# A selective-scan block with a gated FFN: six of sixteen states on GpSimd instead of five, and GpSimd no longer waits for VectorE's FP8 conversion

## The chip, the cores and the metric
One core of a Trainium2 chip runs the whole program. The metric is the device time of one execution in microseconds; lower is better. In the text, PE is TensorE, DVE is VectorE, ACT is ScalarE, POOL is GpSimd and SP is SyncE, the queue that issues the loads and stores.

## The reference
The input is x, of 4 batches of 512 positions with 512 features. Its layer norm `xn` goes into two branches, and their results are added to x.

```python
# branch 1: state-space model, DI = 1024 channels, N = 16 states, R = 128
proj = einsum('blh,eh->bel', xn, Win); hs, gate = proj[:, :DI], proj[:, DI:]
hs   = silu(causal_depthwise_conv4(hs) + bconv)
dt_in, Bm, Cm = split(einsum('bdl,pd->blp', hs, Wx), [R, N, N])
dt   = softplus(dt_in @ Wdt.T + bdt)
dA   = exp(-exp(A_log)[:, n] * dt);  dBu = dt * Bm[n] * hs
h_t  = dA_t * h_{t-1} + dBu_t                 # a scan over the 512 positions, per channel and state
y    = sum_n h[n] * Cm[n] + hs * D
out1 = (y * silu(gate)) @ Wout.T
# branch 2: FFN in FP8, 2048 hidden features
act  = gelu(q(xn) @ q(w_gating[0])) * (q(xn) @ q(w_gating[1]))
out2 = q(act) @ q(w_linear)
return x + out1 + out2
```

## The kernel before
The program has two blocks. The first (`block_a`) does the layer norm, the projection of the hidden channels, the convolution and dt, and leaves its results in DRAM. The change doesn't touch it. The second (`block_b`) does the scans, the gate, the FFN and the output projection. All lines that follow are of the second block, unless said otherwise.

**Units.** Channels lie on the 128 partitions and positions along the free axis, so a batch has 8 tiles of channels, k = 0 to 7, and a tile of a batch is a unit: u = 8b + k, 32 in all. A unit runs over the 16 states n. `run_units` writes out the first four units, then loops three times over units k = 4 to 7 and the next batch's k = 0 to 3, then writes out the last four. Every engine has its own list of instructions, in the order of the code, and they meet at semaphores only.

**One state.** ACT makes `da` = exp(neg_a * dt) into one of four PSUM banks (L887); it waits for the state four before to have left its bank. POOL makes `dbu` = (dt * hs) * B (L928), into one of 8 buffers. DVE scans (L985). For most states ("own", `OWN`, 11 of them) the scan's result stays in the `da` bank, and DVE multiplies it with C into `prod` one state later (L954, `times_c`); `prod` has 8 slots. For the states in `POOLED` (1, 4, 7, 9 and 12) the scan writes into `hp` in SBUF, and POOL multiplies that with C (L939), right behind the `dbu` three states later (`POOL_LAG`). PE adds each product, transposed by a matmul with the identity, into the bank `yT` (L1104); own products at their state, pooled ones four states later (`ADDED`).

**Beside the states.** The lists `FFN`, `OUT_B`, `GATE` and `OUT_A_LIN` say after which state of a unit PE does a piece of the FFN (L1062, L1083), of the gate's projection (L1074) and of the output projection (L1026); a piece that begins at -3 is done whole before the unit's first state. In units k = 0 to 4 PE makes FFN tiles and ACT copies them to bf16 (L895, `gate_bf` and `up_bf`). In the unit after, k = 1 to 5, ACT applies the GELU ahead of the `exp` of state `GELU` (L867, with a table load before and after), and DVE, behind the scan and the product of state `GELU_USED`, multiplies the two bf16 tiles (L1000) and clamps the result to FP8 (L1003). Both work on 3 x 512 elements per partition, 4 x 512 in k = 5. POOL waits on the semaphore of L1003 (`act8_ready`) ahead of the `hp` of state `PORT_GIVEN` = 4. ACT takes the sum of the unit before out of PSUM and makes its silu gate at state 6; DVE multiplies them at state 7 (L960). DVE adds the halves of the output projection into `acc` (L966, L972) at the states in `OUT_A_ADDED` and `OUT_B_ADDED`.

Of the kernel before, what the change touches and what calls it, by code (L numbers as in the profile page):

```python
# [44 lines left out]
SLOTS = 4  # L45
WINS = 4
DTS = 4
SWITCH, GATED, GELU = 6, 7, 1
DBUS = 8
POOLED = (1, 4, 7, 9, 12)  # L50
POOL_LAG, PE_LAG = 3, 4
HPS = 5
Y, M = len(POOLED), N - len(POOLED)
OWN = tuple(n for n in range(N) if n not in POOLED)
PRODS = 8
ADDED = {n: [m for m in POOLED if min(m + PE_LAG, N - 1) == n] for n in range(N)}


# [3 lines left out]
HIDS = (3, 3, 3, 3, 4)  # L62
FFN_UNITS, MOST = len(HIDS), max(HIDS)
FFN, FFN_COPIED = (5, 5, 5, 5, 4), (10, 10, 10, 10, 8)
OUT_B, OUT_B_ADDED = (11, -3, -3, -3), (15, 5, 5, 5)
GATE = (12, 11, 11, 11, 12, 12, 12, 10)
OUT_A_LIN = {4: (), 5: (("out_a", 0, -3), ("lin", 0, 8), ("out_a", 1, 10)),
             6: (("out_a", 2, -3), ("lin", 1, 5), ("lin", 2, 9)), 7: (("out_a", 3, -3), ("lin", 3, 6))}
MADE = {group[:2]: k for k in OUT_A_LIN for group in OUT_A_LIN[k]}
OUT_A_ADDED = {(5, 5): 0, (5, 15): 1, (6, 4): 2, (7, 4): 3}  # L70
LIN_COPIED = {(5, 15): 0, (6, 12): 1, (6, 15): 2, (7, 13): 3}
GELU_USED, PORT_GIVEN = 4, 4
BACK = 4


# [548 lines left out]
def block_b(nc, xT, win_gate, wout, outT, ident, neg_a, ahead, dram):  # L624
# [10 lines left out]
    with ExitStack() as ctx:  # L635
# [23 lines left out]
        dbu = sb("dbu", [P, DBUS, L])  # L659
        prod = sb("prod", [P, PRODS, L])  # L660
        hp = sb("hp", [P, HPS, L])
        gate_bf = sb("gate_bf", [P, MOST, L], BF16)
# [26 lines left out]
        act_bf_ready, act8_ready = sem("act_bf_ready"), sem("act8_ready")  # L689
# [4 lines left out]
        waited = sem("waited_b")  # L694
# [20 lines left out]
        def state_left(u, n):  # L715

            if n in POOLED:
                return scanned, u * N + n + 1
# [22 lines left out]
        def _(sp):  # L741
# [53 lines left out]
            def loads(b, k, opening):  # L795
                u = b * KU + k
                last_batch = isinstance(b, int) and not opening
                if not (opening and k == 0) and not (last_batch and k == KU - 1):

                    wait(da_ready, u * N)  # L800
                    wait(dbu_ready, u * N)
                    wait(prod_used, u * M - M + 1 + PRODS)
                    load_unit(u + 1, (k + 1) % 2)
# [48 lines left out]
        def _(act):  # L852
            def sum_of(u, k):

                act.wait_ge(hp_used, u * Y + Y + HPS)
                nc.scalar.activation(y_t[:, :], yT[k % 2][:, :], ACT.Copy).then_inc(y_t_ready, 1)
# [53 lines left out]
        @block.gpsimd  # L910
        def _(pool):
            def body(b, k, opening):
                u = b * KU + k
                for n in range(N):

                    if n == 0:
                        pool.wait_ge(unit_loaded[k % 2], unit_loads(b, k))
                    if k == 0 and n % NS == 0:

                        if n >= G_AHEAD * NS:  # L920
                            pool.wait_ge(b_loaded[n // NS], b * 16 + 16)
                        elif not opening:
                            pool.wait_ge(b_loaded[n // NS], b * 16)
                        elif n == 0:
                            pool.wait_ge(b_head_loaded, 16 * (B - 1))
                    if not (opening and k == 0 and n < DBUS):
                        pool.wait_ge(scanned, u * N + n - DBUS + 1)
                    nc.gpsimd.tensor_tensor(dbu[:, n % DBUS, :], unit[:, k % 2, 1, :], b_all[n // NS][:, n % NS, :], ALU.mult).then_inc(dbu_ready, 1)  # L928
                    m = n - POOL_LAG
                    if m in POOLED:  # L930

                        i = POOLED.index(m)
                        if 1 <= k <= FFN_UNITS and m == PORT_GIVEN:
                            pool.wait_ge(act8_ready, b * FFN_UNITS + k)
                            pool.sem_inc(waited, 1)
                        pool.wait_ge(scanned, u * N + m + 1)
                        if k == 0 and (m % NS == 0 or m - 1 not in POOLED):
                            pool.wait_ge(c_loaded[m // NS], b * 16 + 16)
                        nc.gpsimd.tensor_tensor(hp[:, i % HPS, :], hp[:, i % HPS, :], c_all[m // NS][:, m % NS, :], ALU.mult).then_inc(hp_ready, 1)  # L939

            run_units(pool, body)

        @block.vector
        def _(dve):
            def times_c(b, k, n):

                u = b * KU + k
                r = OWN.index(n)
                slot = (k * M + r) % PRODS
                dve.wait_ge(scanned, u * N + n + 1)  # L950
                dve.wait_ge(prod_used, u * M + r + 1)
                if k == 0 and (n % NS == 0 or n - 1 not in OWN):
                    dve.wait_ge(c_loaded[n // NS], b * 16 + 16)
                nc.vector.tensor_tensor(prod[:, slot, :], da[n % SLOTS][:, :], c_all[n // NS][:, n % NS, :], ALU.mult).then_inc(prod_ready, 1)  # L954

            def gated(u, k):

                dve.wait_ge(back_mm, u + 1)
                dve.wait_ge(sg_ready, u + 1)
                nc.vector.tensor_tensor(y2[:, k, :], yT[k % 2][:, :], sg[:, :], ALU.mult).then_inc(y2_ready, 1)  # L960

            def add_first_half(b, h):

                dve.wait_ge(acc_loaded[h], b * 16 + 16)
                dve.wait_ge(out_a_mm, b * HT + h + 1)
                nc.vector.tensor_tensor(acc[:, h, :], mm[plan[(MADE["out_a", h], "out_a", h)][0]][:, :], acc[:, h, :],  # L966
                                        ALU.add).then_inc(out_a_added, 1)

            def add_second_half(b, h, bank):
                dve.wait_ge(out_b_mm, b * HT + h + 1 + HT)  # L970
                dve.wait_ge(out_a_added, b * HT + h + 1)
                nc.vector.tensor_tensor(acc[:, h, :], bank[:, :], acc[:, h, :], ALU.add).then_inc(out_b_added, 1)  # L972

            def body(b, k, opening):
                u = b * KU + k
                first = opening and k == 0
                for n in range(N):
                    dve.wait_ge(da_ready, u * N + n + 1)
                    dve.wait_ge(dbu_ready, u * N + n + 1)
                    state = da[n % SLOTS][:, :]  # L980
                    if n in POOLED:
                        i = POOLED.index(n)
                        dve.wait_ge(hp_used, u * Y + i + 1)
                        state = hp[:, i % HPS, :]
                    nc.vector.tensor_tensor_scan(state, da[n % SLOTS][:, :], dbu[:, n % DBUS, :], 0.0,  # L985
                                                 ALU.mult, ALU.add).then_inc(scanned, 1)

                    if n > 0 and n - 1 in OWN:
                        times_c(b, k, n - 1)
                    elif n == 0 and k > 0:  # L990
                        times_c(b, k - 1, N - 1)
                    elif n == 0 and not opening:
                        times_c(b - 1, KU - 1, N - 1)
                    if k < HT and n == OUT_B_ADDED[k] and not opening:
                        add_second_half(b - 1, k, mm[plan[(k, "out_b", k)][0]])
                    if 1 <= k <= FFN_UNITS and n == GELU_USED:

                        tiles = gate_bf[:, 0:HIDS[k - 1], :]
                        dve.wait_ge(gelu_ready, b * FFN_UNITS + k)
                        nc.vector.tensor_tensor(tiles, tiles, up_bf[:, 0:HIDS[k - 1], :], ALU.mult).then_inc(act_bf_ready, 1)  # L1000
                        dve.wait_ge(act_bf_ready, b * FFN_UNITS + k)
                        dve.sem_inc(waited, 1)
                        nc.vector.tensor_scalar(act8[:, sum(HIDS[:k - 1]):sum(HIDS[:k]), :].bitcast(FP8), gate_bf[:, 0:HIDS[k - 1], :],  # L1003
                                                FP8_MAX, -FP8_MAX, ALU.min, ALU.max, saturate=False).then_inc(act8_ready, 1)
                    if n == GATED and not first:
                        gated(u - 1, (k - 1) % KU)
                    if (k, n) in OUT_A_ADDED:
                        add_first_half(b, OUT_A_ADDED[k, n])

            run_units(dve, body)  # L1010
            times_c(B - 1, KU - 1, N - 1)
            gated(B * KU - 1, KU - 1)
            for h in range(HT):
                add_second_half(B - 1, h, last_banks[h])

        @block.tensor
        def _(pe):
# [90 lines left out]
            def body(b, k, opening):  # L1108
# [12 lines left out]
                for n, pieces in enumerate(after):  # L1121
# [5 lines left out]
                    for m in ADDED[n]:  # L1127
                        i = POOLED.index(m)
                        pe.wait_ge(hp_ready, u * Y + i + 1)
                        add_state(k, hp[:, i % HPS, :], i == Y - 1).then_inc(hp_used, 1)  # L1130
                    if n == BACK and not first:
# [3 lines left out]

            pe.sem_inc(prod_used, PRODS)
            pe.sem_inc(hp_used, HPS)
            pe.sem_inc(out_b_mm, HT)
# [57 lines left out]
```

## Time and profile before

| | |
|---|---|
| time, median of 3 runs | 1155.15 us (1154.45 to 1157.29) |
| profiled execution: its time, its span | 1155.15 us, 1153.4 us |
| DVE busy, share of the span | 1043.4 us, 90% |
| PE busy | 929.4 us, 81% |
| POOL busy | 926.8 us, 80% |
| ACT busy | 784.4 us, 68% |
| second block | from 243.6 us to the end |

The span is what the profile covers, from the first instruction to the last; the execution's own time is 1.75 us longer. An engine's busy time counts its compute instructions, not its waits and not the issue of transfers. Successive instructions of an engine overlap by some 0.08 us, so in the timeline the distance from start to start says what one costs, and the duration is a little longer.

### The profile page before, as it was taken

To read this page: it belongs to the slowest core of one execution; us is meant where nothing else is said; L and a number is where in the kernel's file an instruction comes from. 1 tells how busy PE (TensorE), PEld (TensorE's weight loads), DVE (VectorE), ACT (ScalarE), POOL (GpSimd) and SP (SyncE) were. 2 spreads that over 40 slices of the span, in tenths; PEclk is the share of its full clock that TensorE was granted. 3 is DMA by queue.
4 is the path that set the end of the run, shared out by engine and by line. 5 is a ranking of instruction groups with operands and counts; after the bars stand their busy time and mean duration, and the time that the engine had idled before them with its cause. 6 is when DMAs were issued, how large, how long until landed. Compare 5 with 4: busy or idle time off the path is not lost.

```text
span 1153.4 us, 17056 instructions
## 1 busy us (share of the span) xinstructions
PE 929.4 (81%) x4304; PEld 573.9 (50%) x4304; DVE 1043.4 (90%) x1237; ACT 784.4 (68%) x1117; POOL 926.8 (80%) x751
## 2 busy tenths in 40 slices
PE   4979788846778799888877988887879797787988
PEld 3646465423444455454544544544545454454554
DVE  6958778479999999999999999999999999999994
ACT  4778887557777755767686557777856677777551
POOL 4333435289999999989989999998989989999992
PEclk9989999879888899889988999998989899989999
DMA  7566767883111216522202183321112932212100
GB/s 275 207 230 221 264 227 269 310 330 139 51 55 38 82 38 223 207 93 76 84 22 83 59 288 128 125 74 58 58 53 79 319 109 69 74 55 74 38 1 37
DMA packets 53188, 150.53 MB, mean 131 GB/s; under 512 B 5729, under 2 KB 14049, under 8 KB 50017
## 3 DMA queue, kind: packets, MB, share of 16 engines
q1 hardware_dynamic: 53088, 149.41, 37.2%
q8 instruction: 38, 0.62, 0.2%
q14 instruction: 62, 0.50, 0.1%
HBM read 111.37 MB, written 38.01 MB: 130 GB/s over the span
## 4 chain that ended last, share of the span: by engine, by line
POOL 38%; DVE 15%; issue 14%; PE 5%; ACT 5%; POOLq 1%; DVEq 1%; ACTq 0%
POOL dbu L928 29%; POOL hp L939 9%; DVE da L985 4%; DVE prod L954 4%; DVE hp L985 3%; DVE gate_bf L1000 2%; DVE act L1003 2%; PE yT L1104 1%; PE mm L1026 1%; PE mm L1062 1%; ACT da L887 1%; ACT gate_bf L867 1%; ACT L868 1%; ACT L867 1%; PE da L1026 1%
## 5 line engine op out<-in xcount | busy, mean ns | idle before, releaser
L887 ACT ACTIVATE da<-unit,neg_a 128x512 f32<-128x512 f32 x512 | 340.4, 684 | 269.4 <-DVE prod L954 259.8
L928 POOL TENSOR_TENSOR dbu<-unit,b_head 128x512 f32<-128x512 f32 x384 | 478.9, 1285 | 8.3 <-issue 3.7
L985 DVE TENSOR_TENSOR_SCAN da<-da,dbu 128x512 f32<-128x512 f32 x352 | 417.8, 1215 | 12.3 <-POOL dbu L928 6.7
L1104 PE MATMUL yT<-ident,prod 128*128 128x128 f32 x1408 | 237.9, 299 | 155.3 <-DVE prod L954 154.6
L1104 PEld LDWEIGHTS yT<-ident,prod 128*128 128x128 f32 x1408 | 176.5, 152 | 284.5 <-DVE prod L954 244.6
L939 POOL TENSOR_TENSOR hp<-hp,c_head 128x512 f32<-128x512 f32 x128 | 164.1, 1282 | 54.9 <-DVE act L1003 46.5
L985 DVE TENSOR_TENSOR_SCAN hp<-da,dbu 128x512 f32<-128x512 f32 x160 | 193.0, 1206 | 8.1 <-ACT da L887 8.1
L954 DVE TENSOR_TENSOR prod<-da,c_head 128x512 f32<-128x512 f32 x256 | 170.4, 666 | 0.0
L928 POOL TENSOR_TENSOR dbu<-unit,b_all 128x512 f32<-128x512 f32 x128 | 160.7, 1285 | 0.0
L1062 PE MATMUL mm<-xn_b,w_sb 128*128 128x512 fp8e4 x512 | 148.6, 426 | 3.3 <-ACT gate_bf L895 2.4
L1074 PE MATMUL mm<-xnT_b,wgate 128*128 128x512 f32 x256 | 127.9, 597 | 1.8 <-ACT gate_bf L895 1.7
L1026 PE MATMUL mm<-y,wout_sb 128*128 128x512 f32 x240 | 111.9, 594 | 0.6 <-ACT gate_bf L895 0.6
L1104 PE MATMUL yT<-ident,hp 128*128 128x128 f32 x640 | 104.5, 290 | 0.0
L286 POOL TENSOR_TENSOR hs_lo<-hs,hs_hi 128x512 fp32r<-128x512 f32 x32 | 43.5, 1362 | 70.3 <-ACT hs_hi L465 70.3
L289 POOL TENSOR_TENSOR dt_du<-dt_du,hs 128x512 f32<-128x512 f32 x32 | 41.1, 1285 | 54.9 <-DVE dt_du L405 54.6
L1062 PEld LDWEIGHTS mm<-xn_b,w_sb 128*128 128x128 fp8e4 x512 | 53.7, 108 | 60.1 <-issue 30.0
L1104 PEld LDWEIGHTS yT<-ident,hp 128*128 128x128 f32 x640 | 82.1, 150 | 0.0
L350 DVE SCALAR_TENSOR_TENSOR conv<-proj,cols_sb,conv 128x511 f32<-128x511 f32 (+2 forms) x96 | 71.4, 747 | 7.8 <-ACT conv L446 5.4
L1083 PE MATMUL mm<-act,w_sb 128*128 128x512 fp8e4 x256 | 68.4, 403 | 0.0
L954 DVE TENSOR_TENSOR prod<-da,c_all 128x512 f32<-128x512 f32 x96 | 64.3, 670 | 0.0
L520 PE MATMUL proj<-xnT_lo,win_hi 128*128 128x512 f32 x128 | 55.5, 433 | 8.8 <-ACT xnT L427 5.2
L1026 PEld LDWEIGHTS mm<-y,wout_sb 128*128 128x128 f32 x240 | 42.9, 190 | 39.1 <-issue 36.7
(107 smaller groups left out, 1252.4 us busy)
## 6 DMA issues: line engine op xcount, KB each, us to landing
unit<-unit_d SPq DMA_DIRECT2D x32, 768.0 KB, 4.3
unit_d<-dt_du SPq DMA_DIRECT2D x32, 512.0 KB, 2.7
wf<-in_wffn SPq DMA_DIRECT2D x12, 1024.0 KB, 6.1
c_head<-bc_d SPq DMA_DIRECT2D x24, 512.0 KB, 5.3
b_head<-bc_d SPq DMA_DIRECT2D x18, 512.0 KB, 5.2
unit_d<-hsd SPq DMA_DIRECT2D x32, 256.0 KB, 4.6
w_sb<-w_d SPq DMA_DIRECT2D x64, 128.0 KB, 3.3
wgate<-in_win_gate SPq DMA_DIRECT2D x32, 256.0 KB, 2.6
```

Source lines behind the costliest of these rows:

```text
L350: ins = nc.vector.scalar_tensor_tensor(out=conv[:, k % 2, back:L], in0=proj[k % 3][:, 0:L - back], scalar=cols_sb[:, k, C_TAP + TAPS - 1 - ...
L520: nc.tensor.matmul(bank, hi, low, start=start, stop=False)
L887: nc.scalar.activation(da[n % SLOTS][:, :], unit[:, k % 2, 0, :], ACT.Exp, scale=neg_a[:, k, n:n + 1]).then_inc(da_ready, 1)
L928: nc.gpsimd.tensor_tensor(dbu[:, n % DBUS, :], unit[:, k % 2, 1, :], b_all[n // NS][:, n % NS, :], ALU.mult).then_inc(dbu_ready, 1)
L939: nc.gpsimd.tensor_tensor(hp[:, i % HPS, :], hp[:, i % HPS, :], c_all[m // NS][:, m % NS, :], ALU.mult).then_inc(hp_ready, 1)
L954: nc.vector.tensor_tensor(prod[:, slot, :], da[n % SLOTS][:, :], c_all[n // NS][:, n % NS, :], ALU.mult).then_inc(prod_ready, 1)
L985: nc.vector.tensor_tensor_scan(state, da[n % SLOTS][:, :], dbu[:, n % DBUS, :], 0.0, ALU.mult, ALU.add).then_inc(scanned, 1)
L1026: return nc.tensor.matmul(bank[:, :], wout_sb[:, c, h * P:(h + 1) * P], y2[:, c, :], start=(c == first), stop=(c == KU // 2 - 1))
L1062: ins = nc.tensor.matmul(bank[:, :], wffn[:, k % 2, j, f, s, :].bitcast(FP8), xn8[:, f, :].bitcast(FP8), start=(f == 0), stop=(f == HT - 1))
L1074: ins = nc.tensor.matmul(bank[:, :], wgate[:, k % 2, c * P:(c + 1) * P], xnT[:, c, :], start=(c == 0), stop=(c == 3))
L1083: ins = nc.tensor.matmul(bank[:, :], wlin[:, i, h * P:(h + 1) * P].bitcast(FP8), act8[:, i, :].bitcast(FP8), start=(i == 0), stop=(i == HI ...
L1104: ins = nc.tensor.matmul(yT[k % 2][:, t * P:(t + 1) * P], product[:, t * P:(t + 1) * P], ident[:, :], start=False, stop=last, is_transpose ...
```

## The change
One more state is pooled: `POOLED` becomes (0, 2, 5, 7, 10, 12), with six `hp` buffers instead of five and five `prod` slots instead of eight. POOL's wait on `act8_ready` and the constant `PORT_GIVEN` go. DVE's two operations on the FFN tiles, which stood together behind state 4, are split: L1000 stays behind state 4, L1003 goes behind state 5. ACT's GELU moves from ahead of the second `exp` of a unit to ahead of the third. Four of DVE's adds move by one state (n = 5 to 4).

```diff
-SWITCH, GATED, GELU = 6, 7, 1
+SWITCH, GATED, GELU = 6, 7, 2
-POOLED = (1, 4, 7, 9, 12)
+POOLED = (0, 2, 5, 7, 10, 12)
-HPS = 5
+HPS = 6
-PRODS = 8
+PRODS = 5
-OUT_B, OUT_B_ADDED = (11, -3, -3, -3), (15, 5, 5, 5)
+OUT_B, OUT_B_ADDED = (11, -3, -3, -3), (15, 4, 4, 4)
-OUT_A_ADDED = {(5, 5): 0, (5, 15): 1, (6, 4): 2, (7, 4): 3}
+OUT_A_ADDED = {(5, 4): 0, (5, 15): 1, (6, 4): 2, (7, 4): 3}
-GELU_USED, PORT_GIVEN = 4, 4
+GELU_USED = (4, 4, 4, 4, 4)
...
                     if m in POOLED:
 
                         i = POOLED.index(m)
-                        if 1 <= k <= FFN_UNITS and m == PORT_GIVEN:
-                            pool.wait_ge(act8_ready, b * FFN_UNITS + k)
-                            pool.sem_inc(waited, 1)
                         pool.wait_ge(scanned, u * N + m + 1)
...
-                    if 1 <= k <= FFN_UNITS and n == GELU_USED:
+                    if 1 <= k <= FFN_UNITS and n == GELU_USED[k - 1]:
 
                         tiles = gate_bf[:, 0:HIDS[k - 1], :]
                         dve.wait_ge(gelu_ready, b * FFN_UNITS + k)
                         nc.vector.tensor_tensor(tiles, tiles, up_bf[:, 0:HIDS[k - 1], :], ALU.mult).then_inc(act_bf_ready, 1)
+                    if 1 <= k <= FFN_UNITS and n == GELU_USED[k - 1] + 1:
+
                         dve.wait_ge(act_bf_ready, b * FFN_UNITS + k)
                         dve.sem_inc(waited, 1)
                         nc.vector.tensor_scalar(act8[:, sum(HIDS[:k - 1]):sum(HIDS[:k]), :].bitcast(FP8), gate_bf[:, 0:HIDS[k - 1], :],
```

## Rows read from the trace of the kernel before

**Rows 1.** The page's busy times, and the busy time of each engine in two stretches.
```profile
PE 929.4 (81%) x4304; PEld 573.9 (50%) x4304; DVE 1043.4 (90%) x1237; ACT 784.4 (68%) x1117; POOL 926.8 (80%) x751
...
core 0: us, PE busy (x) PEld busy (x) DVE busy (x) ACT busy (x) POOL busy (x), PEclk, DMA share, GB/s
0.00:240.00 240.00, 189.04 (x704) 123.68 (x704) 176.77 (x269) 175.83 (x273) 99.56 (x79) 0.96 0.71 254
240.00:1154.00 914.00, 740.34 (x3600) 450.21 (x3600) 866.60 (x968) 608.55 (x844) 827.27 (x673) 0.91 0.29 98
```

**Rows 2.** Waits of POOL and DVE, 240 to 1154: total us, times, longest.
```profile
POOL hp L939 <- DVE act L1003: 46.5, 20, 2.7
POOL hp L939 <- DVE hp L985: 8.4, 7, 2.2
...
POOL dbu L928 <- DVE da L985: 1.1, 2, 0.6
...
DVE hp L985 <- ACT da L887: 8.1, 14, 0.9
...
DVE act L1003 <- DVE gate_bf L1000: 2.5, 16, 0.2
```

**Rows 3.** Timeline of POOL, unit k=7 of batch 0: start, length, xcount.
```profile
435.97 6.20 POOL L928 TENSOR_TENSOR dbu<-unit,b_head 128x512 f32<-128x512 f32 x5
...
461.77 2.52 POOL L928 TENSOR_TENSOR dbu<-unit,b_head 128x512 f32<-128x512 f32 x2
```

**Rows 4.** Timeline of DVE, the same unit.
```profile
438.94 1.22 DVE L985 TENSOR_TENSOR_SCAN da<-da,dbu 128x512 f32<-128x512 f32 x1
...
459.44 0.66 DVE L954 TENSOR_TENSOR prod<-da,c_head 128x512 f32<-128x512 f32 x1
460.02 2.34 DVE L985 TENSOR_TENSOR_SCAN da<-da,dbu 128x512 f32<-128x512 f32 x2
...
464.58 1.22 DVE L985 TENSOR_TENSOR_SCAN da<-da,dbu 128x512 f32<-128x512 f32 x1
```

**Rows 5.** Timeline of POOL and of DVE, 278 to 283 (k=1, batch 0).
```profile
277.94 2.51 POOL L928 TENSOR_TENSOR dbu<-unit,b_head 128x512 f32<-128x512 f32 x2
...
278.72 2.55 DVE L1000 TENSOR_TENSOR gate_bf<-gate_bf,up_bf 128x1536 bf16<-128x1536 bf16 x1
```

**Rows 6.** Timeline of DVE, 500 to 504 (k=1, batch 1).
```profile
500.95 0.94 DVE L1000 TENSOR_TENSOR gate_bf<-gate_bf,up_bf 128x1536 bf16<-128x1536 bf16 x1
502.06 0.96 DVE L1003 TENSOR_SCALAR act<-gate_bf 128x1536 fp8e4<-128x1536 bf16 x1 [0.15 <-DVE gate_bf L1000]
502.93 1.22 DVE L985 TENSOR_TENSOR_SCAN da<-da,dbu 128x512 f32<-128x512 f32 x1
```

**Rows 7.** Timelines of DVE and of POOL in the first block, 16 to 19.
```profile
16.06 1.75 DVE L333 TENSOR_TENSOR xnT_lo<-xnT,xnT_hi 128x512 fp32r<-128x512 f32 x1
...
15.81 1.45 POOL L277 TENSOR_TENSOR win_lo<-win_rest,win_hi 128x512 fp32r<-128x512 f32 x1
...
17.22 1.71 POOL L277 TENSOR_TENSOR win_lo<-win_rest,win_hi 128x512 fp32r<-128x512 f32 x1
```

**Rows 8.** Durations of L277 on POOL, ns, min/median/max.
```profile
L277 POOL TENSOR_TENSOR win_lo<-unit,win_hi x4: 1275/1414/1467, 13.1 to 26.1; 128x512 fp32r<-128x512 f32 x4
```

**Rows 9.** Timelines of DVE and of POOL, 55 to 59, first block.
```profile
56.72 1.36 DVE L384 TENSOR_SCALAR w<-wf 128x2048 fp8e4<-128x2048 f32 x1
...
55.71 1.27 POOL L286 TENSOR_TENSOR hs_lo<-hs,hs_hi 128x512 fp32r<-128x512 f32 x1 [1.19 <-ACT hs_hi L465]
```

**Rows 10.** Durations of L384 on DVE, ns, min/median/max.
```profile
L384 DVE TENSOR_SCALAR w<-wf x12: 1216/1228/2327, 32.5 to 215.6; 128x2048 fp8e4<-128x2048 f32 x12
```

**Rows 11.** Groups of instructions, 240 to 1154: xcount, busy us, mean ns, idle before.
```profile
L1000 DVE TENSOR_TENSOR gate_bf<-gate_bf,up_bf 128x2048 bf16<-128x2048 bf16 x4 | 4.9, 1226 | 0.0
L1003 DVE TENSOR_SCALAR act<-gate_bf 128x2048 fp8e4<-128x2048 bf16 x4 | 4.9, 1226 | 0.6 <-DVE gate_bf L1000 0.5
```

**Rows 12.** Timeline of the end, POOL's and DVE's last.
```profile
1129.23 1.31 POOL L939 TENSOR_TENSOR hp<-hp,c_all 128x512 f32<-128x512 f32 x1
...
1132.67 1.26 DVE L954 TENSOR_TENSOR prod<-da,c_all 128x512 f32<-128x512 f32 x2
```

**Rows 13.** Timeline of ACT around the GELU of u = 10.
```profile
517.27 0.68 ACT L887 ACTIVATE da<-unit,neg_a 128x512 f32<-128x512 f32 x1
517.97 1.28 ACT L867 ACT_TABLE_LOAD   x1
...
522.06 1.91 ACT L887 ACTIVATE da<-unit,neg_a 128x512 f32<-128x512 f32 x3
```

**Rows 14.** Timeline of PE, 637 to 644 (k=6, batch 1).
```profile
640.93 3.60 PE L1026 MATMUL mm<-y,wout_sb 128*128 128x512 f32 x8
```

## The prediction, made before the changed kernel had run
> **What bounds the kernel now.** I read the page first: VectorE (DVE) is busy 90% of the span, GpSimd (POOL) 80%, TensorE 81%, ScalarE 68% [rows 1]. A share over the whole span hides that the two blocks of the program differ, so I took the busy time of each engine in two stretches. The change touches only the second block, which runs from 243.6 us to the end; there DVE is busy 867 of 914 us and POOL 827 [rows 1]. Next the waits of that stretch, by engine [rows 2]. POOL's idle time has one large entry, 46.5 us in 20 pieces, before `hp` L939 and ended by `act` L1003: that is the explicit wait on `act8_ready`, once in each unit with k = 1 to 5 (20 units). The rest of POOL's waits for DVE are 8.4 and 1.1 us. DVE's own waits are small and scattered. Last I read single units in the timeline. Unit k=7 of the first batch has no FFN work on DVE, and both engines run through it without a pause: POOL's first `dbu` starts at 435.97 and the next unit's at 461.77, so 25.80 us for its 21 operations, 1.229 us each [rows 3]; DVE's first scan starts at 438.94 and the next unit's at 464.58, so 25.64 us [rows 4]. So the kernel is balanced: in such a unit both engines are the bound, and POOL is the slower one by 0.16 us. Where k = 1 to 5, DVE has two bf16/FP8 operations more (L1000, L1003) and POOL stands still for them.
>
> **Five states become six on POOL.** Each unit gets one more POOL multiplication and one product fewer on DVE. POOL goes from 21 to 22 operations: 32 units x 1.229 us = +39.3 us of POOL time. Since POOL already has no pause in k=6 and 7, nothing there hides it; for k = 1 to 5 it could only go where the wait was. DVE saves one start-to-start pitch of a product, 0.59 us (459.44 to 460.02 in [rows 4]): 32 x 0.59 = 18.9 us. A unit like k=7 then asks 25.05 us of DVE and 22 x 1.229 = 27.03 us of POOL, so POOL is the bound there by 2 us.
>
> **The wait on `act8_ready` goes.** That gives POOL back 46.5 us [rows 2]. What is queued behind it is all of POOL. Of the 9.5 us in which POOL waited for scans I take all as gone too, since DVE has less to do per unit; the other end is that none goes.
>
> **What takes its place.** POOL now issues straight through DVE's L1000 and L1003. In the kernel before, L1000 never runs beside POOL: at 278.72 it is issued while a `dbu` runs, another `dbu` follows, and it ends 0.82 us after that second one ended (277.94 + 2.51 = 280.45; 278.72 + 2.55 = 281.27) [rows 5]. With POOL idle it takes 0.94 us and L1003 0.96 us [rows 6]. So L1000 needs something that POOL's multiplication holds. Does POOL wait in turn? The second block can't show it, as POOL stops there by hand, but the first can. At 16.06 a DVE subtraction with two SBUF operands waits for the POOL subtraction that ends at 17.26, then holds POOL off until 17.81, that is 0.55 us; POOL's next one, from 17.22, takes 1.71 us [rows 7] against 1.275 undisturbed [rows 8]: POOL loses 0.43, the hold less 0.12 us. L384, a clamp to FP8 like L1003, also waits for POOL: it ends 1.10 us after POOL's operation ended at 56.98 [rows 9], where its shortest is 1.22 [rows 10], so 0.12 to 0.13 us of such an operation lie ahead of the hold.
> Holds are then 0.82 us for L1000 and 0.96 - 0.13 = 0.83 for L1003 at 1536 elements, and about 1.09 and 1.10 at 2048 (k=5; both take 1.23 there, [rows 11]). Less 0.12 each, POOL loses 1.41 us in 16 units and 1.95 in 4: 22.6 + 7.8 = 30.4 us. The bounds: nothing (if only DVE gives way), and the whole operation, 20 units of 1.9 to 2.5 us, 40 us. I take 30.4, from the rows that show POOL's side.
> The Trainium skill states for this pair (SBUF — State Buffer, section "Who interferes with whom") that a DVE instruction with two SBUF inputs, or in a 2-port mode, and a GpSimd instruction that reads SBUF take the shared ports as a lock for the whole instruction, and the other fully blocks. The trace agrees on both sides in the first block, but POOL's loss is 0.12 us less than the hold. By the rule's whole instruction the sum below would come out some 10 us higher, an estimate from that page.
>
> **Sum on POOL.** +39.3 - 46.5 - 9.5 + 30.4 = +13.7 us. POOL's last operation ended at 1130.5 us (1129.23 + 1.31) and would end at 1144.2. DVE's last product ended at 1133.9, 3.4 us behind POOL [rows 12]; with POOL as the bound the last scan starts when the last `dbu` is done, one `hp` (1.23) before POOL's end, so the last product ends at about -1.23 + 1.12 + 0.67 = 0.5 us after it: the tail gets 2.9 us shorter. The rest of the tail (transposes, the final projection, four adds) isn't touched. Span: 1153.4 + 13.7 - 2.9 = 1164.2.
>
> **Is DVE then really hidden?** In units k = 1 to 4 POOL needs 27.03 + 1.41 = 28.4 us. DVE needs 25.05, plus the two operations, which cost 1.83 us back to back (500.95 to 502.93 less the 0.15 us wait between them, [rows 6]), plus a wait for the running POOL operation before each, 0 to 1.23 us: 26.9 to 29.3, in the mean 28.1. So DVE is nearly as long, and its lateness is bounded: POOL's `hp` of state m stands three `dbu` behind and waits for that scan, so POOL feels a DVE that is more than some 2.5 us late. Then there is the GELU. It moves from before the second `exp` to before the third, and ScalarE needs 5.4 us from the start of the `exp` before it to the end of the one behind (517.27 to 517.97 + 4.09 + 0.69, [rows 13]). Its start waits for product 13; from there DVE reaches the third scan after three scans and two products, 3 x 1.12 + 2 x 0.59 = 4.5 us. So DVE loses up to 0.9 us in these units, against 8.1 us in 14 pieces at the second scan now [rows 2]. If DVE is ever the later of the two in k = 1 to 5, this adds 0 to 0.5 us a unit, 0 to 10 in all; as the mean favours POOL I take 2 us.
>
> **The edits at nothing.** `PRODS` 8 to 5: a slot comes round after five products and at least as many scans, 9 us, and TensorE's longest stretch of other work between states in the units that I read is 3.6 us [rows 14]; uncovered it would be a DVE wait of that difference. `HPS` 6 keeps one slot per pooled state, and each is reused a unit (25 us) later. Splitting L1003 off behind the next scan removes the 0.15 us wait between the pair (2.5 us in all, [rows 2]) on DVE, which isn't the bound, and makes two separate meetings with POOL instead of one, already counted. Nothing waits early for `act8`: `lin` comes in k >= 5, and ScalarE's next write of `gate_bf` (L895) stands at n = 8 or 10: at n = 8 (k = 4) it may wait for L1003, while DVE still has the scans 6 to 8 ahead, 3.4 us. The moves of the adds from n = 5 or 15 to 4: 0.6 us each wherever they stand; TensorE has made those banks before the unit's first state (first piece -3). SP's queue gets no new issue, and POOL issues no DMA.
>
> **Against the median.** The profiled run took 1155.15 us, 1.75 more than its span, and that is also the median. 1164.2 + 1.75 + 2 = 1168 us, 1.1% slower.
>
> **Rivals.**
> (a) *POOL isn't held off.* If `dbu` goes on under L1000 and L1003, the 30.4 us vanish: POOL changes by -16.7 and ends at 1113.8, DVE by -18.9 and ends at 1115, and the kernel takes 1155.15 - 19 = 1136 us. For: in the second block only DVE is ever seen waiting. Against: rows 7 to 10 show POOL's operation stretched. This decides from a loss of under 0.8 us a unit (16.7 / 20). Chance 0.15.
> (b) *Only one of the two holds POOL off.* Half of 30.4: 1168 - 15 = 1153, hardly a change. Chance 0.10.
> (c) *POOL goes first at a boundary.* At 278.72 the DVE operation had waited 1.7 us and a later `dbu` still started before it [rows 5]; in the first block DVE got in at the first boundary [rows 7]. If each of the 40 loses one boundary more, DVE needs 28.1 + 2.46 = 30.6 us against POOL's 28.4, 2.1 x 20 = 42 us more, less some 2.5 us of lateness made good per batch in k = 6, 7, 0: 1168 + 32 = 1200. The same page of the Trainium skill says that whoever issues first gets the pair; the row at 278.72 disagrees, the one at 16.06 agrees. Chance 0.12.
> (d) *DVE gets in only when POOL stops at a semaphore.* POOL then runs three to five operations on, until an `hp` waits for a scan behind the stuck operation: by hand some 3.8 and 3.1 us more per unit, 33.8 against 28.2 us now, about 1155 + 110 = 1265. Chance 0.03.
>
> **How the numbers follow.** The forecast has 0.60 and its own range is 1160 to 1180 (POOL's block between 25 and 40 us, DVE's lateness 0 to 10). From 1136 to 1190 all is held but most of (c), (d) and a little below (a): under 2 in 10 left out. A measurement of this kernel tells 0.3% (3.5 us) from no change. Slower: most of the forecast, (c), (d): 0.71. Faster: (a) and half of (b): 0.20. The same: 0.09.
>
> **What would show it.** POOL's idle before `hp` L939 for L1003 at zero, and POOL busy over 93% of the second block. `dbu` or `hp` operations of 1.9 to 2.4 us, 40 of them, beside 1.28 for the rest; none of them would be (a). L1000 and L1003 between 0.94 and 2.2 us; over 2.5 us speaks for (c). Units k=7, 6 and 0 at 27.0 us where now 25.6; DVE waiting for `dbu` L928 at many scans, in the place of ScalarE waiting for DVE. Units k = 1 to 4 near 28.5. The forecast is wrong if POOL's time under DVE's two operations isn't lost, or if DVE, not POOL, ends the units k = 1 to 5.

## The result, and the profile after

The changed kernel takes 1200.2 us (1196.7 to 1201.6) against 1154.8 us: a ratio of 1.0392, with a 95% interval of 1.0372 to 1.0411. The prediction said slower, and by 13 us; it is slower by 45. The profiled execution took 1195.9 us, its span is 1194.1 us. Repeated runs of the changed kernel lie between 1196 and 1204 us, those of the kernel before, over all rounds, between 1153 and 1161; one run of it that took 3943 us is left out as slow.

The page's busy times and the shares of the chain that ended last, of the changed kernel, and below them the shares in the kernel before:

```profile
PE 939.8 (79%) x4294; PEld 580.9 (49%) x4304; DVE 1070.6 (90%) x1205; ACT 786.1 (66%) x1117; POOL 987.8 (83%) x783
...
POOL 56%; issue 15%; DVE 4%; PE 2%; ACT 1%; POOLq 1%; DVEq 0%
...
POOL 38%; DVE 15%; issue 14%; PE 5%; ACT 5%; POOLq 1%; DVEq 1%; ACTq 0%
```

POOL is busy 61 us longer than in [rows 1], and its share of the chain went from 38% to 56%. Its waits and the ones of DVE for ACT, total us, times, longest, answer to [rows 2]:

```profile
POOL hp L936 <- DVE hp L982: 35.3, 37, 2.9
POOL dbu L928 <- issue: 5.8, 2, 2.9
...
POOL dbu L928 <- DVE da L982: 2.0, 2, 1.1
...
DVE hp L982 <- ACT da L887: 16.7, 15, 1.5
```

The wait on `act8_ready` is gone with its 46.5 us, but POOL's waits for scans, which the prediction put at zero, went from 9.5 to 37.3 us. A unit without FFN work does what was forecast; POOL's first `dbu` of unit k=7, and of the unit behind it, as in [rows 3]:

```profile
444.88 1.31 POOL L928 TENSOR_TENSOR dbu<-unit,b_head 128x512 f32<-128x512 f32 x1
...
471.92 1.32 POOL L928 TENSOR_TENSOR dbu<-unit,b_head 128x512 f32<-128x512 f32 x1
```

That is 27.04 us for 22 operations. The miss is in the units k = 1 to 4, which take 30.1 us of POOL in the mean (28.8 to 31.4) where 28.4 were forecast. The durations of DVE's two FFN operations (min/median/max, ns; L997 was L1000, L1002 was L1003) show what is new:

```profile
L997 DVE TENSOR_TENSOR gate_bf<-gate_bf,up_bf x20: 1090/2334/4711, 277.9 to 1099.6; 128x1536 bf16<-128x1536 bf16 x16, 128x2048 bf16<-128x2048 bf16 x4
...
L1002 DVE TENSOR_SCALAR act<-gate_bf x20: 1534/1662/1929, 284.2 to 1103.5; 128x1536 fp8e4<-128x1536 bf16 x16, 128x2048 fp8e4<-128x2048 bf16 x4
```

And this is how it comes about, in the timelines of POOL and of DVE in unit k=2 of batch 1:

```profile
540.08 2.52 POOL L928 TENSOR_TENSOR dbu<-unit,b_head 128x512 f32<-128x512 f32 x2
544.63 1.27 POOL L936 TENSOR_TENSOR hp<-hp,c_head 128x512 f32<-128x512 f32 x1 [2.02 <-DVE hp L982]
545.86 3.22 POOL L928 TENSOR_TENSOR dbu<-unit,b_head 128x512 f32<-128x512 f32 x2
...
541.08 2.33 DVE L997 TENSOR_TENSOR gate_bf<-gate_bf,up_bf 128x1536 bf16<-128x1536 bf16 x1
543.34 1.21 DVE L982 TENSOR_TENSOR_SCAN hp<-da,dbu 128x512 f32<-128x512 f32 x1
544.47 0.66 DVE L951 TENSOR_TENSOR prod<-da,c_head 128x512 f32<-128x512 f32 x1
545.05 1.66 DVE L1002 TENSOR_SCALAR act<-gate_bf 128x1536 fp8e4<-128x1536 bf16 x1
```

L997 is issued at 541.08 while the `dbu` of state 7 runs. That one ends at 541.4, but L997 doesn't get its turn: the `dbu` of state 8 goes first and ends at 542.6. Then POOL has nothing it may do: its next operation is the `hp` of state 5, and the scan of state 5 stands behind L997 on DVE. Only now L997 runs; it ends at 543.41, 0.81 us after POOL. Scan 5 follows, and POOL starts at 544.63, after 2.02 us of idling. L1002 goes as forecast: it waits for the running `hp`, gets in at that boundary (where one POOL operation ends and the next would begin), and stretches the next `dbu` (two of them take 3.22 us, not 2.52).

Of the 20 L997, 13 had to wait until POOL stood still, and 7 got in at the first boundary. The longest, 4.71 us at 277.9, let three later `dbu` go first. Here it was two, behind the one that ran (the timelines of DVE and of POOL in unit k=5, batch 1):

```profile
631.82 4.48 DVE L997 TENSOR_TENSOR gate_bf<-gate_bf,up_bf 128x2048 bf16<-128x2048 bf16 x1
...
631.51 3.70 POOL L928 TENSOR_TENSOR dbu<-unit,b_head 128x512 f32<-128x512 f32 x3
```

All 20 L1002 got in at the first boundary.

What goes with it, in this trace and those of eleven other runs, is how long POOL has run since it last stood idle, be it for 0.02 us. I count the meetings in which one of these DVE operations was issued while a POOL operation ran and POOL's next one followed without a pause. If POOL had run at most 8 operations since its last stop, the DVE operation got in at the first boundary in 159 meetings of 159. After 12 to 14 operations it did in 22 of 61, after 15 and more in none of 66; other numbers didn't occur. In the changed kernel alone these are 22 of 22, 5 of 12 and 0 of 6. At 541.08 POOL had run 13 operations since its last stop; at 545.05 its running `hp` was the first behind a stop. This is read from traces: no run varied it alone, and why it should matter isn't shown.

**The ledger of POOL**, changed against before: operations +39.3, the wait on `act8_ready` -46.5, waits for scans +27.8, stretched operations +20.6 (27 of them longer than 1.4 us, their length over 1.283 us summed), the loop's own pauses +2.1. That is +43.3 us; it begins 2.3 us earlier and ends at 1172.6 in place of 1130.5, +42.1, so 1 us is left open. The tail behind POOL is 21.5 us, 1.4 shorter.

### The profile page after: what moved, and what is told of

It reads as the page before. It is cut to its first block, busy times and chain, and to the rows that moved or that the text cites. A ratio compares the mean times of both kernels' runs of the same rounds, so it can differ in the third digit from the quotient of the medians.

```text
span 1194.1 us, 17013 instructions
## 1 busy us (share of the span) xinstructions
PE 939.8 (79%) x4294; PEld 580.9 (49%) x4304; DVE 1070.6 (90%) x1205; ACT 786.1 (66%) x1117; POOL 987.8 (83%) x783
## 4 chain that ended last, share of the span: by engine, by line
POOL 56%; issue 15%; DVE 4%; PE 2%; ACT 1%; POOLq 1%; DVEq 0%
POOL dbu L928 43%; POOL hp L936 13%; DVE gate_bf L997 1%; DVE hp L982 1%; DVE da L982 1%; PE mm L1025 1%; DVE prod L951 1%; PE da L1025 1%; POOLq L927 0%; PE yT L1103 0%; POOLq L933 0%; ACT gate_bf L867 0%; ACT da L887 0%; ACT L868 0%; ACT L867 0%
## 5 line engine op out<-in xcount | busy, mean ns | idle before, releaser
L928 POOL TENSOR_TENSOR dbu<-unit,b_head 128x512 f32<-128x512 f32 x384 | 501.3, 1338 | 11.3 <-issue 5.8
L982 DVE TENSOR_TENSOR_SCAN da<-da,dbu 128x512 f32<-128x512 f32 x320 | 383.1, 1218 | 10.8 <-POOL dbu L928 7.8
L1103 PE MATMUL yT<-ident,prod 128*128 128x128 f32 x1280 | 222.2, 302 | 186.0 <-DVE prod L951 184.7
L1103 PEld LDWEIGHTS yT<-ident,prod 128*128 128x128 f32 x1280 | 158.1, 152 | 312.8 <-DVE prod L951 283.8
L982 DVE TENSOR_TENSOR_SCAN hp<-da,dbu 128x512 f32<-128x512 f32 x192 | 231.8, 1207 | 30.3 <-ACT da L887 16.7
L936 POOL TENSOR_TENSOR hp<-hp,c_head 128x512 f32<-128x512 f32 x160 | 205.3, 1283 | 35.6 <-DVE hp L982 35.3
L1061 PE MATMUL mm<-xn_b,w_sb 128*128 128x512 fp8e4 x512 | 145.2, 425 | 6.2 <-ACT gate_bf L895 5.9
L951 DVE TENSOR_TENSOR prod<-da,c_head 128x512 f32<-128x512 f32 x224 | 149.3, 667 | 0.0
L1103 PE MATMUL yT<-ident,hp 128*128 128x128 f32 x768 | 129.3, 296 | 0.0
L1103 PEld LDWEIGHTS yT<-ident,hp 128*128 128x128 f32 x768 | 102.3, 155 | 0.0
```

The lines of the kernel that those rows point to most:

```text
L1061: ins = nc.tensor.matmul(bank[:, :], wffn[:, k % 2, j, f, s, :].bitcast(FP8), xn8[:, f, :].bitcast(FP8), start=(f == 0), stop=(f == HT - 1))
L1103: ins = nc.tensor.matmul(yT[k % 2][:, t * P:(t + 1) * P], product[:, t * P:(t + 1) * P], ident[:, :], start=False, stop=last, is_transpose ...
```

## The experiments

Each edit is against the kernel named in its line. The two DVE operations are L997 and L1002 unless said otherwise; an edit above them moves their lines. Times are medians with their ratio to the kernel before, run beside them on the same chip.

| kernel | us | ratio (95%) |
|---|---|---|
| before, without the wait (b_nowait) | 1194.4 | 1.0342 (1.0307 to 1.0378) |
| changed, wait at state 2 (a_wait) | 1207.4 | 1.0452 (1.0408 to 1.0496) |
| changed, wait at state 8 (a_wait8) | 1177.8 | 1.0196 (1.0178 to 1.0214) |
| changed, tiny product (a_tiny) | 1184.0 | 1.0251 (1.0218 to 1.0283) |
| changed, tiny product and clamp (a_none) | 1165.3 | 1.0086 (1.0064 to 1.0108) |
| changed, clamp in the product's place (a_clamp2) | 1199.8 | 1.0380 (1.0346 to 1.0415) |
| changed, both one state later (a_pos5) | 1220.6 | 1.0540 (1.0513 to 1.0566) |
| changed, both side by side (a_adj) | 1204.3 | 1.0410 (1.0389 to 1.0430) |
| changed, GELU earlier (a_gelu1) | 1201.4 | 1.0416 (1.0394 to 1.0438) |
| before, GELU later (b_gelu2) | 1154.3 | 0.9989 (0.9972 to 1.0006) |
| before, fewer slots (b_bufs4) | 1156.3 | 1.0010 (0.9995 to 1.0025) |
| before, one operation for two (b_one) | 1150.5 | 0.9957 (0.9940 to 0.9975) |

### Taking the wait away alone

```diff
-                        if 1 <= k <= FFN_UNITS and m == PORT_GIVEN:
-                            pool.wait_ge(act8_ready, b * FFN_UNITS + k)
-                            pool.sem_inc(waited, 1)
```


> The kernel before with POOL's wait on act8_ready taken away and nothing else (five pooled states, L1000 and L1003 side by side). Theory P (port turns): without the wait POOL doesn't pause, and DVE's bf16 product (L1000 of before) must let several dbu go first until POOL stops at a semaphore; it then takes 2.5 to 4.5 us in most units where it took 1.19 in the mean, and the kernel takes 1180 to 1205 us. Theory R (the sixth state alone costs, POOL has no time for it): the wait was idle time, DVE was the bound beside it, and the kernel takes 1148 to 1158 us.

1194.4 us, within theory P's bounds: with five pooled states as before, the missing wait alone costs 39 us. Theory R falls. But only the first unit went as theory P said (7.4 us for the product), so its number is right in part by luck. The timelines of DVE and of POOL in unit k=1 of batch 1 (the clamp is L1000 here):

```profile
508.07 2.04 DVE L997 TENSOR_TENSOR gate_bf<-gate_bf,up_bf 128x1536 bf16<-128x1536 bf16 x1
510.26 1.78 DVE L1000 TENSOR_SCALAR act<-gate_bf 128x1536 fp8e4<-128x1536 bf16 x1 [0.15 <-DVE gate_bf L997]
511.97 1.22 DVE L982 TENSOR_TENSOR_SCAN da<-da,dbu 128x512 f32<-128x512 f32 x1
...
508.01 1.28 POOL L936 TENSOR_TENSOR hp<-hp,c_head 128x512 f32<-128x512 f32 x1
509.24 3.92 POOL L928 TENSOR_TENSOR dbu<-unit,b_head 128x512 f32<-128x512 f32 x2
```

Here the product comes just behind the start of an `hp`, waits 1.23 us for it, and gets in at the first boundary, as does the clamp, which waits for a stretched `dbu`. The pair takes 508.07 to 511.97 = 3.90 us of DVE, where it took 1.98 in POOL's pause [rows 6]. Over all 20 units, from each start to the next operation's, the two take 84.7 us of DVE where they took 45.5: 39.2 us more, as much as the whole loss. POOL got nothing for it:

```profile
POOL hp L936 <- DVE hp L982: 68.3, 43, 6.0
```

It waited 46.5 us for `act8` and 8.4 for scans before. So even without a lost turn, two operations that each wait for a running POOL operation cost DVE 39 us, where POOL was to gain 46.5.

### Putting the wait back, with six pooled states

```diff
+                        if 1 <= k <= FFN_UNITS and m == 2:
+                            pool.wait_ge(act8_ready, b * FFN_UNITS + k)
+                            pool.sem_inc(waited, 1)
...
-                    if 1 <= k <= FFN_UNITS and n == GELU_USED[k - 1] + 1:
+                    if 1 <= k <= FFN_UNITS and n == GELU_USED[k - 1]:
```


> The changed kernel with POOL's wait on act8_ready put back (ahead of the hp of state 2) and the two DVE operations side by side again; six pooled states stay. Theory P: DVE's product runs in POOL's pause and takes 0.95 to 1.5 us; what is left is POOL's 39 us for the sixth state less the waits for scans: 1175 to 1187 us. Theory R: the pause comes on top of the 39 us, 1200 to 1225 us.

1207.4 us, the rival's number, and my theory's missed. POOL waits 77.8 us for the clamp, 3.9 us a unit, since its pause comes after the `dbu` of state 5 and DVE isn't there yet. Whether that was the place or the sixth state, the next one tells; the wait moved to the `dbu` of state 8, and the pair behind state 5:

```diff
+                    if 1 <= k <= FFN_UNITS and n == 8:
+                        pool.wait_ge(act8_ready, b * FFN_UNITS + k)
+                        pool.sem_inc(waited, 1)
                     if not (opening and k == 0 and n < DBUS):
...
-GELU_USED = (4, 4, 4, 4, 4)
+GELU_USED = (5, 5, 5, 5, 5)
...
-                    if 1 <= k <= FFN_UNITS and n == GELU_USED[k - 1] + 1:
+                    if 1 <= k <= FFN_UNITS and n == GELU_USED[k - 1]:
```


> The changed kernel with POOL's wait on act8_ready put back, but ahead of the dbu of state 8, and DVE's pair side by side behind state 5, so that DVE reaches the pair as POOL reaches its pause; in a_wait POOL stood still 3.9 us a unit, as its pause came too early. Theory: POOL's pause falls to 2.0 to 2.6 us in 20 units, POOL is the bound, and the sum of the prediction with the wait kept is 1155 + 39.3 - 9.5 - 2.9 = 1182: 1177 to 1190 us. Rival (six states cost more than POOL's 39 us, wherever the pause is): 1198 us or more.

1177.8 us, 22 us faster than the changed kernel though it waits. POOL's waits:

```profile
POOL dbu L931 <- DVE act L1005: 46.3, 20, 2.9
```

The timeline of DVE with a pair in that pause (k=1, batch 1; here L1000 and L1005):

```profile
511.74 0.95 DVE L1000 TENSOR_TENSOR gate_bf<-gate_bf,up_bf 128x1536 bf16<-128x1536 bf16 x1
512.84 0.96 DVE L1005 TENSOR_SCALAR act<-gate_bf 128x1536 fp8e4<-128x1536 bf16 x1 [0.15 <-DVE gate_bf L1000]
```

POOL has no wait for a scan left. Counted in this order, the 45 us come in two halves: 22.6 us for the sixth state on POOL (the sum gives 39.3 - 9.5 - 2.9 = 27), and 22.4 us for the two operations meeting POOL unplanned. The order matters: with five pooled states the wait was worth 39 us (b_nowait), and 22.6 and 39 would make 62, not 45. Of the two places for the wait this is the better one, and still 2% behind the kernel before.

### How much of it is the operations' length

```diff
-                        nc.vector.tensor_tensor(tiles, tiles, up_bf[:, 0:HIDS[k - 1], :], ALU.mult).then_inc(act_bf_ready, 1)
+                        nc.vector.tensor_tensor(tiles[:, :, 0:8], tiles[:, :, 0:8], up_bf[:, 0:HIDS[k - 1], 0:8], ALU.mult).then_inc(act_bf_ready, 1)
```


> The changed kernel with DVE's bf16 product made on 8 of each 512 positions only, so the product with the up branch is left out for the rest. Its data time falls from 0.81 us to almost nothing, its operands stay two SBUF tiles. Theory P: what it costs is the wait for a turn, not its length: it still takes 1 to 3.5 us in most units, and the time falls by no more than 20 x 0.8 = 16 us, to 1184 to 1195 us. Rival H (the hold is what costs): it takes 0.1 to 1.3 us, POOL no longer waits for the scan of state 5, and the kernel takes 1150 to 1165 us.

1184.0 us, 16 us less than the changed kernel, about the 0.81 us that the product had lasted once it ran, in each of 20 units. The timelines of DVE and of POOL, unit k=3, batch 1:

```profile
567.93 1.53 DVE L997 TENSOR_TENSOR gate_bf<-gate_bf,up_bf 128x24 bf16<-128x24 bf16 x1
...
566.93 2.50 POOL L928 TENSOR_TENSOR dbu<-unit,b_head 128x512 f32<-128x512 f32 x2
570.67 1.27 POOL L936 TENSOR_TENSOR hp<-hp,c_head 128x512 f32<-128x512 f32 x1 [1.24 <-DVE hp L982]
```

A product of 24 elements a partition takes 1.53 us; it ends only when POOL has stopped, at 569.4. POOL still stands still for scan 5. With the clamp made tiny as well (and the FP8 tile set to zero once at the start, 1.76 us):

```diff
-                        nc.vector.tensor_scalar(act8[:, sum(HIDS[:k - 1]):sum(HIDS[:k]), :].bitcast(FP8), gate_bf[:, 0:HIDS[k - 1], :],
+                        nc.vector.tensor_scalar(act8[:, sum(HIDS[:k - 1]):sum(HIDS[:k]), 0:8].bitcast(FP8), gate_bf[:, 0:HIDS[k - 1], 0:8],
```


> The changed kernel with both of DVE's FFN operations on 8 of each 512 positions only; the rest of the product and of the clamp is left out, and the FP8 tile is set to zero once at the start (up to 9 us). Theory C: the waits for a turn stay. Against the kernel with the tiny product alone (1184 us) only POOL's stretch of 0.70 us by the clamp goes, 14 us in all: 1168 to 1178 us. Rival (without their length the two operations cost nothing, POOL's 22 operations are the bound at 27.0 us a unit): 1137 to 1147 us.

1165.3 us, 19 us less and 3 below theory C's bounds, 18 above the rival's. POOL's waits for scans fell to 17.4 us in 16 pieces, and 10 of the 20 products waited for a stop, 15 with the tiny product alone. So 35 of the changed kernel's 45 us go when the two operations have next to no length: they lengthen POOL's stops and stretch its operations. What is left, 18 to 28 us above what the rival expected for no cost at all (1137 to 1147 us), doesn't come from their length.

### Is it the form of the operation, or its place

```diff
-                        nc.vector.tensor_tensor(tiles, tiles, up_bf[:, 0:HIDS[k - 1], :], ALU.mult).then_inc(act_bf_ready, 1)
+                        dve.sem_inc(waited, 1)
+                        nc.vector.tensor_scalar(act8[:, sum(HIDS[:k - 1]):sum(HIDS[:k]), :].bitcast(FP8), tiles,
+                                                FP8_MAX, -FP8_MAX, ALU.min, ALU.max, saturate=False).then_inc(act_bf_ready, 1)
```


> The changed kernel with the bf16 product replaced by the clamp to FP8 that follows later anyway (one SBUF tile in, same 3 or 4 x 512 elements, same 0.83 us of hold); the product with the up branch is left out. Theory P-form (an operation with two SBUF inputs loses its turn, a clamp gets it at the first boundary, as L1002 of the changed kernel did 20 times in 20): both take 0.96 to 2.2 us, POOL stretches one operation at each (40 in all), and the kernel takes 1162 to 1178 us, near the forecast of 1168. Theory P-place (whatever stands there loses its turn): it takes 2.3 us and more in most units, 1192 to 1202 us.

1199.8 us: the place. The same clamp that gets in at once behind state 5 loses its first boundary behind state 4 in 11 of 20 units (timelines of DVE and of POOL, k=3, batch 1; here it is L998):

```profile
572.08 2.31 DVE L998 TENSOR_SCALAR act<-gate_bf 128x1536 fp8e4<-128x1536 bf16 x1
...
571.07 2.50 POOL L928 TENSOR_TENSOR dbu<-unit,b_head 128x512 f32<-128x512 f32 x2
575.60 1.27 POOL L936 TENSOR_TENSOR hp<-hp,c_head 128x512 f32<-128x512 f32 x1 [2.03 <-DVE hp L982]
```

By the count above, a place differs in how long POOL has run: 13 operations since its last stop at 572.08, none at the clamp behind state 5. Then the place moved, both operations one state later:

```diff
-GELU_USED = (4, 4, 4, 4, 4)
+GELU_USED = (5, 5, 5, 5, 5)
```


> The changed kernel with the bf16 product behind state 5 and the clamp behind state 6, one state later each. Theory C (circle): where POOL's dbu follow one another the product gets its turn only when POOL stops, and POOL stops at an hp whose scan stands behind the product. The next stop is then the hp of state 7, so the product waits through two operations more, 4 us and longer in many units, POOL stands still for the product and the scans 6 and 7 (3 us and more), and the kernel takes 1205 to 1230 us. Rival (the turn comes at the next boundary, and 2.2 us of POOL's stop had another cause): the place makes no difference, 1195 to 1203 us, or less if DVE is less late there.

1220.6 us, as theory C has it. The product is issued while the `hp` of state 5 runs and lets two `dbu` more go first, until POOL stops at the `hp` of state 7 (timeline of DVE, k=2, batch 1); POOL waits 72.2 us for scans:

```profile
553.91 4.30 DVE L997 TENSOR_TENSOR gate_bf<-gate_bf,up_bf 128x1536 bf16<-128x1536 bf16 x1
```

The pair side by side, the edit of `GELU_USED[k - 1] + 1` as in a_wait, without a wait:

> The changed kernel with the clamp back beside the bf16 product, ahead of scan 5; still no wait on POOL. Theory C: POOL's stop at the hp of state 5 now lasts for both operations and the scan, 0.81 + 0.15 + 0.96 + 1.12 = 3.1 us in place of 2.2, and the stretch of 0.70 us by the clamp goes: POOL's unit changes by +0.2 us and the kernel takes 1198 to 1208 us. Rival (two meetings with POOL instead of one are what costs): 1180 to 1190 us.

1204.3 us, theory C's again. POOL's stop is 3.14 us (timeline of POOL, k=3, batch 1), and its waits for scans are 61.8 us. Splitting the pair, as the change does, may save up to 4 us; the two intervals overlap:

```profile
580.95 1.27 POOL L936 TENSOR_TENSOR hp<-hp,c_head 128x512 f32<-128x512 f32 x1 [3.14 <-DVE hp L982]
```

### The GELU

```diff
-SWITCH, GATED, GELU = 6, 7, 2
+SWITCH, GATED, GELU = 6, 7, 1
```


> The changed kernel with ACT's GELU back ahead of the second exp. Theory P+G (in units k = 1 to 5 DVE and ACT are the path, POOL is not): DVE's wait for ACT of 1.09 us per unit falls to some 0.5 as before the change, and the kernel gets 6 to 14 us faster, 1186 to 1194 us. Rival (POOL is the bound there): no change, 1197 to 1203 us.

1201.4 us, no change; theory P+G falls and the rival holds. DVE's wait for ACT fell from 1.09 to 0.40 us in these units, and L997 took it up (timelines of DVE and of POOL, k=2, batch 1):

```profile
540.61 3.03 DVE L997 TENSOR_TENSOR gate_bf<-gate_bf,up_bf 128x1536 bf16<-128x1536 bf16 x1
...
544.85 1.27 POOL L936 TENSOR_TENSOR hp<-hp,c_head 128x512 f32<-128x512 f32 x1 [2.03 <-DVE hp L982]
```

3.03 us for 2.33: a product that is issued 0.7 us earlier against POOL waits 0.7 us longer, since it ends only 0.81 us behind POOL's stop. The unit takes 30.04 us of POOL, 30.08 without the edit. In the kernel before, the other way round:

```diff
-SWITCH, GATED, GELU = 6, 7, 1
+SWITCH, GATED, GELU = 6, 7, 2
```


> The kernel before with ACT's GELU ahead of the third exp, nothing else. With POOL's wait kept DVE bounds the units k = 1 to 5, so a longer wait of DVE for ACT is paid there: the prediction's hand count gives up to 0.9 us at the third scan where the second one waits about 0.5 now, the changed kernel showed 1.09 us. Theory: +0.4 to +0.6 us in 20 units, 1160 to 1168 us. Rival (hidden behind POOL's pause or by ACT's lead): 1152 to 1158 us.

1154.3 us, no change, which the rival had. DVE waits 8.5 us in 16 pieces for ACT, against 8.1 in 14.

### The slots, and a shorter pair

```diff
-HPS = 5
+HPS = 6
-PRODS = 8
+PRODS = 4
-OUT_B, OUT_B_ADDED = (11, -3, -3, -3), (15, 5, 5, 5)
+OUT_B, OUT_B_ADDED = (11, -3, -3, -3), (15, 4, 4, 4)
-OUT_A_ADDED = {(5, 5): 0, (5, 15): 1, (6, 4): 2, (7, 4): 3}
+OUT_A_ADDED = {(5, 4): 0, (5, 15): 1, (6, 4): 2, (7, 4): 3}
```


> The kernel before with four prod slots instead of eight (one fewer than the change has, since 88 products a batch divide by four and not by five), six hp slots, and the four adds at state 4. The prediction's step that these cost nothing: 1153 to 1158 us, no change. Rival (DVE waits for TensorE to free a product slot): a wait of DVE for TensorE before L954 and 1160 us or more.

1156.3 us, no change: the slots (four here, one fewer than in the change) and the moved adds cost nothing. The last run asks whether the kernel before is bound by the pair:

```diff
-                        nc.vector.tensor_tensor(tiles, tiles, up_bf[:, 0:HIDS[k - 1], :], ALU.mult).then_inc(act_bf_ready, 1)
-                        dve.wait_ge(act_bf_ready, b * FFN_UNITS + k)
                         dve.sem_inc(waited, 1)
-                        nc.vector.tensor_scalar(act8[:, sum(HIDS[:k - 1]):sum(HIDS[:k]), :].bitcast(FP8), gate_bf[:, 0:HIDS[k - 1], :],
-                                                FP8_MAX, -FP8_MAX, ALU.min, ALU.max, saturate=False).then_inc(act8_ready, 1)
+                        nc.vector.tensor_tensor(act8[:, sum(HIDS[:k - 1]):sum(HIDS[:k]), :].bitcast(FP8), tiles,
+                                                up_bf[:, 0:HIDS[k - 1], :], ALU.mult, saturate=False).then_inc(act8_ready, 1)
```


> The kernel before with DVE's two operations made one: gate times up straight to FP8; the clamp to +-240 and the rounding to bf16 between are left out. POOL's wait stays. If units k = 1 to 5 of the kernel before are bound by DVE and its pair, each gets shorter by what the one operation saves of the pair's 1.98 us: 0.25 us at one element a cycle (1.73 us), 1.0 us at two (0.95 us). So 1135 to 1140 us if it runs at two, 1149 to 1152 us at one; 1155 us if the pair isn't on the path.

1150.5 us, 4.7 us faster, within the bounds for the slower of the two rates, and the one operation takes at least 1.75 us where 1.73 were expected. So the kernel before is bound by that pair in k = 1 to 5. It is the only version that beats both kernels, but it leaves out the clamp.

## Why the prediction was wrong

The sign was right; the size, 13 us for 45, was not, and 1200 us lies above the range of 1160 to 1180.

- *Six states on POOL.* Right: 27.04 us for a unit k=7 (27.03 forecast), and 22.6 us for the sixth state with the wait kept, where the forecast's own terms give 27.
- *POOL is held off by DVE's two operations.* Right for the clamp: 20 stretched operations, 0.70 us each in k = 1 to 4. For the product only in 7 of 20.
- *"A wait for the running POOL operation before each, 0 to 1.23 us."* **This step failed.** It took the next boundary as DVE's turn. The forecast's own first row on this, the product at 278.72 [rows 5], had lost a boundary; I left it to rival (c) at 0.12. In 13 of 20 units the product waited until POOL stopped at a semaphore.
- *"Its lateness is bounded", 2 us in all.* Failed with it. The semaphore at which POOL stops waits for the scan that is queued behind the waiting product: POOL loses the product (0.81), the scan (1.12) and the way between, 2.02 or 2.03 us in 11 units and 2.89 in two with k = 5, where the product was to cost it 0.70. In the terms of the sum: the waits for scans, set at -9.5 us, came out at +27.8, 37.3 off; the stretch, set at 30.4, came out at 20.6. The 13 stops are 28 us of the waits.
- *The POOL waits for scans "all gone".* Against 9.5 us, b_nowait alone has 70 us of them (68.3 and 1.9).
- *The GELU.* The hand count gave 0.9 us, 1.09 were measured; it changed no time, in either kernel. Hidden in the changed one by the product's wait for POOL's stop.
- *The edits at nothing.* Right for slots and adds. Splitting the pair, also put at nothing, gains 0 to 4 us (a_adj).
- *The rivals.* (a) and (b) are out. (c) gave 1200 us and (d) 1265. What happened has (c)'s size and (d)'s mechanism: not one boundary more at each of 40 meetings, but a wait for POOL's stop at 13 of the 20 products and none at the clamps. That (c) gave the right number is luck. Rival (d) took three to five operations and both meetings; in the steady units it is one `dbu`, because POOL's stop is near.

The Trainium skill (SBUF — State Buffer, section "Who interferes with whom") says that issue order decides who blocks. By the starts in the trace the clamps agree and 13 of the 20 products don't: at 541.08 one starts 0.2 us ahead of a `dbu` that ran first. The Trainium skill also says there that the other side fully blocks. DVE's side agrees; on POOL's side the `dbu` behind a clamp takes 1.99 us for 1.28, a loss of 0.71 where the clamp ran 0.81 us on (545.90 to 546.71).

Shown: the wait's removal costs 39 us alone; 35 of the 45 us go with the length of the two operations, but a product of next to no length still loses its turn and leaves POOL standing for a scan; losing the turn goes with the place and not with the form; and a planned pause is 22 us cheaper. Open: why a waiting DVE operation loses the turn when POOL has run long without a stop, and what decides after 12 to 14 operations. Two meetings of the changed kernel (776.7, lost, and 806.8, got in), both 0.3 us ahead of the boundary and both 13 operations behind POOL's last stop, ended differently.

## What to carry to other kernels

When VectorE and GpSimd both have no slack and share something, an explicit wait on GpSimd for VectorE's short operations need not be idle time that can be won back: look at what the operation takes inside the pause and what it would take outside, and put the pause where VectorE arrives. Before a wait is taken away, look at what the other engine will do at its next semaphore: if that waits for work queued behind the blocked operation, the two stop each other. Look too at how long it has run without a stop when the blocked operation comes: here that went with who got the turn. And one row in a trace that contradicts the convenient reading (one product in 20 that had lost its boundary) deserves the weight of a main case when it is the only row of its kind: the other 19 of the kernel before never met a POOL operation that had another close behind it.

## What the runs showed of the hardware that I had not expected

- A VectorE operation that waits for GpSimd's can let up to five GpSimd operations that start later go first (7.4 us for a product of 0.94, at the start of b_nowait). One with 24 elements a partition loses its turn as well (1.53 us).
- Whether it gets in isn't a matter of its form: a clamp with one SBUF input lost its turn in the same place as the product with two (a_clamp2). It goes with how many operations GpSimd has run since its last stop: at most 8, never lost in 159 meetings; 15 and more, always lost in 66.
- The product straight to FP8 (b_one) takes at least 1.75 us for the 1536 elements that the bf16 product does in 0.94, so one operation saves little over two.
